# Projections of q and k in a 16-head attention from high and low fp32r parts

## The edit

Each weight and each input of q and k is kept as two fp32r parts, high and low. A projection of one row group is then three products, high by high, low by high and high by low, each over all 128 output columns, instead of two fp32 matmuls of 64 columns. The input is split by GpSimd, for each row of the batch; the weights are loaded and split once, ahead of the stage, through the tiles of the probabilities. Only the weights of v stay loaded as they were.

```diff
+        def qk_products(row, k, bk, r, start, stop):
+
+            c = (WK, WK, WQ, WQ2)[k]
+            for i, (w, xx) in enumerate(((w_hi, x_hi), (w_lo, x_hi), (w_hi, x_lo))):
+                ins = nc.tensor.matmul(bank[:, bk, :], w[r, row, c:c + P], xx[r, cols(k % 2, HALF)],
+                                       start=start and i == 0, stop=stop and i == 2)
+            return ins
+
         def project(pe, pi, k, bk):
...
-            if pi == 0 and k < 2:
-                pe.wait_ge(m_xT, k + 1)
-            elif row == 0 and k == 0:
-                pe.wait_ge(g_free, chunk_at(b - 1, 29) + 1)
+            if k == 0:
+                pe.wait_ge(w_low, PAIRS // 2)
+            if k < 2:
+                pe.wait_ge(x_low, k + 1)
             if k < 4:
-                c = (WK, WK, WQ, WQ2)[k]
-                for h in range(2):
-                    ins = nc.tensor.matmul(bank[rows(h), bk, :], wqkv_sb[:, row, c + h * HD:c + (h + 1) * HD], xT_c[:, cols(k % 2, HALF)],
-                                           start=True, stop=True)
+                ins = qk_products(row, k, bk, slice(0, P), True, True)
...
             if k < 4 and t == 0:
-                c = (WK, WK, WQ, WQ2)[k]
-                for h in range(2):
-                    ins = nc.tensor.matmul(bank[rows(h), bk, :], wqkv_sb[rows(r), row, c + h * HD:c + (h + 1) * HD],
-                                           xT_c[rows(r), cols(k % 2, HALF)], start=first, stop=not first)
-                ins.then_inc(c_phalf if first else c_proj, 1)
+                qk_products(row, k, bk, rows(r), first, not first).then_inc(c_phalf if first else c_proj, 1)
...
+        def w_split_vector(v):
+
+            for i in range(PAIRS // 2):
+                w = slice(2 * i, 2 * i + 2)
+                v.wait_ge(load_w[i], 16)
+                nc.vector.tensor_copy(w_hi[:, w, :], raw_weights(i)).then_inc(w_high, 1)
+                v.wait_ge(w_high, i + 1)
+                nc.vector.tensor_tensor(w_lo[:, w, :], raw_weights(i), w_hi[:, w, :].bitcast(F32), ALU.subtract).then_inc(w_low, 1)
+
+        def x_split_gpsimd(p, b, h):
+
+            if b == 0:
+                hold(p, m_xT, h + 1)
+            else:
+                hold(p, g_free, chunk_at(b - 1, 28 + h) + 1)
+                hold(p, c_proj, 6 * (PAIRS * b - 1) + 3 + h)
+            c = cols(h, HALF)
+            nc.gpsimd.tensor_copy(x_hi[:, c], xTs[b % 2][:, c]).then_inc(x_high, 1)
+            p.wait_ge(x_high, 2 * b + h + 1)
+            nc.gpsimd.tensor_tensor(x_lo[:, c], xTs[b % 2][:, c], x_hi[:, c].bitcast(F32), ALU.subtract).then_inc(x_low, 1)
...
         def c_gpsimd(p):
+            for h in range(2):
+                x_split_gpsimd(p, 0, h)
             c_gather(p, 0, range(2))
             for b in range(B - 1):
                 c_scatter(p, b)
+                for h in range(2):
+                    x_split_gpsimd(p, b + 1, h)
                 c_gather(p, b + 1, range(2))
...
             for b in range(1, B):
                 load_slots(sp, b, b - 1)
+                if b == B - 1:
+                    w_load(sp)
                 store_slots(sp, b, b - 1)
```

More of the change, by code:

```diff
@@ L65, in bass_hybrid @@
         xT = sb("xT", [P, S])
-        xT_r = sb("xT_r", [P, S])
         ident = sb("ident", [P, P])
@@ L88, in bass_hybrid @@
         bvv_sb = sb("bvv_sb", [P, PAIRS, P])
-        wqkv_sb = sb("wqkv_sb", [P, PAIRS, 4 * P])
+        wv_sb = sb("wv_sb", [P, PAIRS, P])
         xslots = nc.dram_tensor("xslots", [B * SLOTS, P], F32, kind="Internal").ap()
@@ L137, in bass_hybrid @@
         c_ctx, c_out, c_res = sem("c_ctx"), sem("c_out"), sem("c_res")
+        load_w = [sem(f"load_w{i}") for i in range(PAIRS // 2)]
+        w_high, w_low, x_high, x_low = (sem(n) for n in ("w_high", "w_low", "x_high", "x_low"))
         m_xhat, m_tr, m_xT = (sem(n) for n in ("m_xhat", "m_tr", "m_xT"))
@@ L279, in over_e, with logits_tensor @@
             return t.unsqueeze(2).to_broadcast([P, T, E])
-        def logits_tensor(pe, m, n):
+        def logits_tensor(pe, m, n, xT_r):
             pe.wait_ge(ln_xT, 2 * n + 2)
@@ L349, in beside @@
                 if e == 5:
-                    logits_tensor(pe, m, n)
+                    logits_tensor(pe, m, n, xT_r)
                 if e == E:
@@ L526, in bass_hybrid @@
         xT_hi, xT_lo = (sb(n, [P, S], F32R, stack=stage_a) for n in ("xT_hi", "xT_lo"))
+        xT_r = sb("xT_r", [P, S], stack=stage_a)
         wa_sb = sb("wa_sb", [P, P + 2 * INNER], stack=stage_a)
@@ L703, in bass_hybrid @@
         xTs = [xT, sb("xT1", [P, S], stack=stage_c)]
+        x_hi, x_lo = (sb(n, [P, S], F32R, stack=stage_c) for n in ("x_hi", "x_lo"))
+        w_hi, w_lo = (sb(n, [P, PAIRS, WV], F32R, stack=stage_c) for n in ("w_hi", "w_lo"))
         SC = [(0, 1), (2, 3)]
@@ L754, in project @@
                         ins = nc.tensor.matmul(bank[rows(h), bk, cols(t)], xT_c[:, cols(8 * (k - 4) + 2 * t + h, HD)],
-                                               wqkv_sb[:, row, WV:WV + P], start=True, stop=True)
+                                               wv_sb[:, row, :], start=True, stop=True)
             ins.then_inc(c_proj, 1)
@@ L761, in project_piece @@
             xT_c, bk = xTs[b % 2], PJ[0]
-            if row == 0 and k == 0 and t == 0:
-                pe.wait_ge(g_free, chunk_at(b - 1, 29) + 1)
+            if row == 0 and k < 2 and t == 0:
+                pe.wait_ge(x_low, 2 * b + k + 1)
             if k < 4 and t == 0:
-                c = (WK, WK, WQ, WQ2)[k]
-                for h in range(2):
-                    ins = nc.tensor.matmul(bank[rows(h), bk, :], wqkv_sb[rows(r), row, c + h * HD:c + (h + 1) * HD],
-                                           xT_c[rows(r), cols(k % 2, HALF)], start=first, stop=not first)
-                ins.then_inc(c_phalf if first else c_proj, 1)
+                qk_products(row, k, bk, rows(r), first, not first).then_inc(c_phalf if first else c_proj, 1)
             if k >= 4:
@@ L772, in project_piece @@
                     ins = nc.tensor.matmul(bank[rows(h), bk, cols(t)], xT_c[rows(r), cols(8 * (k - 4) + 2 * t + h, HD)],
-                                           wqkv_sb[rows(r), row, WV:WV + P], start=first and t == 0, stop=not first and t == 3)
+                                           wv_sb[rows(r), row, :], start=first and t == 0, stop=not first and t == 3)
                 if t == 3:
@@ L958, in chunk_piece @@
                     for h in range(2):
-                        ins = nc.tensor.matmul(bank[rows(h), bk, t * E:(t + 1) * E], xT_r[rows(r), cols(2 * t + h, HD)], wr_sb[rows(r), :],
+                        ins = nc.tensor.matmul(bank[rows(h), bk, t * E:(t + 1) * E], xsT[rows(r), cols(2 * t + h, HD)], wr_sb[rows(r), :],
                                                start=first and t == 0, stop=not first and t == T - 1)
@@ L995, in chunk_scalar @@
             if kind == "xr":
-                nc.scalar.activation(xT_r[:, cols(i, HALF)], src, ACT.Copy).then_inc(g_free, 1)
+                nc.scalar.activation(xsT[:, cols(i, HALF)], src, ACT.Copy).then_inc(g_free, 1)
             elif kind == "ln":
@@ L1046, in xhat_vector, with raw_weights, w_load @@
             ins.then_inc(done, 1)
+        def raw_weights(i):
+            return prob[i // 2][i % 2][:, 0:2 * WV].rearrange("p (a c) -> p a c", c=WV)
+        def w_load(sp):
+            hold(sp, a_res, 2 * (B + 1))
+            for i in range(PAIRS // 2):
+                sp.dma_start(raw_weights(i), wqkv[:, 2 * i:2 * i + 2, 0:WV]).then_inc(load_w[i], 16)
+        def w_split_vector(v):
+            for i in range(PAIRS // 2):
+                w = slice(2 * i, 2 * i + 2)
[13 more added lines that the diff above has]
+            nc.gpsimd.tensor_tensor(x_lo[:, c], xTs[b % 2][:, c], x_hi[:, c].bitcast(F32), ALU.subtract).then_inc(x_low, 1)
         def c_norm_vector(v, step, b, piece):
@@ L1379, in _ @@
             sp.dma_start(w2_sb[:], w2.rearrange("e (c p) n -> p e c n", p=P)).then_inc(load_f, 16)
-            sp.dma_start(wqkv_sb[:], wqkv).then_inc(load_c, 16)
+            sp.dma_start(wv_sb[:], wqkv[:, :, WV:]).then_inc(load_c, 16)
             sp.dma_start(bqk_sb[:], bqk).then_inc(load_c, 16)
@@ L1456, in _ @@
             c_scalar(a)
-            ln_scalar(a, 2 * B, xT_r, LN_ROUTE)
+            ln_scalar(a, 2 * B, xsT, LN_ROUTE)
             probs_scalar(a, B)
@@ L1482, in _ @@
                         c_norm_vector(v, step, 0, piece)
+                    w_split_vector(v)
                 if k > 1:
@@ L1508, in _ @@
             ln_tensor(pe, 2 * B, xhat_r, LN_ROUTE)
-            logits_tensor(pe, B, 2 * B)
+            logits_tensor(pe, B, 2 * B, xsT)
             positions(pe, B)
```

## The computation

```python
q = jnp.einsum('bsd,hpd->bhsp', x, q_w) + q_b
k = jnp.einsum('bsd,hpd->bhsp', x, k_w) + k_b
v = jnp.einsum('bsd,hpd->bhsp', x, v_w) + v_b
scores = jnp.einsum('bhqp,bhkp->bhqk', q, k) / jnp.sqrt(jnp.float32(P))
attn = jax.nn.softmax(scores, axis=2)
ctx = jnp.einsum('bhqk,bhkp->bqhp', attn, v)
out = concat @ l_w.T + l_b
```

## The kernel as it stood

| what | before |
|---|---|
| device time, median of 3 | 1590.96 us (1589.64 to 1591.48) |
| the profiled execution, and its span | 1589.26 us, 1587.5 us |
| PE busy; weight loads; VectorE; ScalarE; GpSimd | 1456.7; 952.8; 1041.6; 895.5; 270.0 us |
| share of the chain that ended last, on PE | 83% |
| projection of q and k (L767), 992 matmul records | 254.4 us busy, 590 ns each |
| VectorE, subtraction with fp32r output, 128x512 (L235) | 0.69 us each |

### Profiler output for the unedited kernel

The page is one execution under the profiler, slowest core; times in us unless marked ns, Lnnn a source line. Parts: engine busy times, 40 slices in busy tenths (PEclk is TensorE's granted clock), DMA queues, the critical chain, the costliest instruction groups (busy, mean ns, idle before and its releaser), DMA issues.

```text
span 1587.5 us, 42465 instructions
## 1 busy us (share of the span) xinstructions
PE 1456.7 (92%) x18264; PEld 952.8 (60%) x18264; DVE 1041.6 (66%) x2187; ACT 895.5 (56%) x1697; POOL 270.0 (17%) x295
## 2 busy tenths in 40 slices
PE   6588988999999999999999999999999999999441
PEld 6587884556666655566666565666665556666340
DVE  6755846888665578886556788755668876556501
ACT  3334646656666666666666656666666566665120
POOL 3216452103000030120000402100013030000344
PEclk9699999999999999999999999999999999999765
DMA  8402112101000010010001111100011111000111
GB/s 232 166 26 64 43 49 61 24 18 45 15 15 16 16 52 20 23 40 15 15 15 32 41 33 35 37 15 15 16 36 36 28 32 32 15 15 2 37 54 56
DMA packets 46026, 61.18 MB, mean 39 GB/s; under 512 B 6915, under 2 KB 33952, under 8 KB 45712
## 3 DMA queue, kind: packets, MB, share of 16 engines
q1 hardware_dynamic: 36208, 39.57, 9.1%
q0 software_dynamic: 9632, 18.91, 4.2%
HBM read 23.83 MB, written 20.97 MB: 28 GB/s over the span
## 4 chain that ended last, share of the span: by engine, by line
PE 83%; DMA 5%; POOL 4%; issue 4%; DVE 3%; ACT 1%; SPq 0%; POOLq 0%; ACTq 0%; DVEq 0%
PE bank L841 28%; PE bank L849 28%; PE bank L767 6%; PE bank L782 4%; PE bank L772 4%; PE bank L979 3%; PE bank L975 3%; POOL xslots L500 3%; PE bank L312 2%; PE bank L323 2%; PE bank L936 1%; DMA slots_sb<-xslots 1%; DMA w_sb<-in_w 1%; DMA yslots<-xhat_r 1%; PE bank L619 1%
## 5 line engine op out<-in xcount | busy, mean ns | idle before, releaser
L878 ACT ACTIVATE prob<-bank,nmx 128x1024 f32<-128x1024 f32 x512 | 565.6, 1109 | 372.5 <-DVE nmx L869 372.5
L869 DVE TENSOR_REDUCE nmx<-bank 128x1 f32<-128x1024 f32 x512 | 602.8, 1219 | 224.5 <-PE bank L841 223.8
L849 PE MATMUL bank<-prob,vsc 64*64 64x512 f32 x4096 | 668.3, 591 | 0.1
L841 PE MATMUL bank<-q,k 64*64 64x512 f32 x2048 | 500.7, 593 | 4.2 <-ACT prob L878 3.2
L841 PE MATMUL bank<-q,ks 64*64 64x512 f32 x2048 | 449.9, 591 | 0.1
L849 PEld LDWEIGHTS bank<-prob,vsc 64*64 64x64 f32 x4096 | 236.2, 133 | 144.0 <-issue 106.0
L767 PE MATMUL bank<-xT,wqkv_sb 64*64 64x512 f32 x992 | 254.4, 590 | 0.0
L1336 POOL DMA_INDIRECT yg<-yslots,row_ring x80 | 80.1, 1001 | 808.4 <-PE bank L841 621.0
L841 PEld LDWEIGHTS bank<-q,ks 64*64 64x64 f32 x2048 | 129.1, 133 | 79.2 <-issue 41.3
L841 PEld LDWEIGHTS bank<-q,k 64*64 64x64 f32 x2048 | 133.7, 132 | 69.6 <-issue 45.7
L782 PEld LDWEIGHTS bank<-wl_sb,ctxT 64*64 64x64 f32 x1984 | 109.8, 133 | 47.8 <-PE bank L782 29.4
(11 more groups left out here) (215 smaller groups left out, 1558.7 us busy)
## 6 DMA issues: line engine op xcount, KB each, us to landing
ks<-k SPq DMA_DIRECT2D x64, 256.0 KB, 3.7
slots_sb<-xslots SPq DMA_DIRECT2D x8, 640.0 KB, 4.6
yslots<-slots_sb SPq DMA_DIRECT2D x8, 640.0 KB, 3.9
xslots<-xhat_r POOLq DMA_DIRECT2D x5, 512.0 KB, 7.4
yslots<-xhat_r POOLq DMA_DIRECT2D x5, 512.0 KB, 13.0
w_sb<-in_w SPq DMA_DIRECT2D x1, 2048.0 KB, 9.2
wqkv_sb<-in_wqkv SPq DMA_DIRECT2D x1, 2048.0 KB, 18.7
xslots<-xhat_r,row_s POOLq DMA_INDIRECT x128, 2.2
```

The source lines that it names most:

```text
L841: ins = nc.tensor.matmul(bank[rows(c), SC[h][n], :], kk[r, cols(2 * j + c, HD)], qst[pi % 2][r, cols(n, HALF)], start=True, stop=True)
L849: ins = nc.tensor.matmul(bank[rows(h), CX[n], :], vsc[s][rows(r), rows(h)], prob[g % 3][h][rows(r), cols(n, HALF)], start=(j == 0 and firs ...
L869: nc.vector.tensor_reduce(nmx[:, 2 * s + h:2 * s + h + 1], bank[:, SC[h][0]:SC[h][0] + 2, :], mybir.AxisListType.XY, ALU.max, negate=True) ...
L878: nc.scalar.activation(prob[g % 3][h][:].rearrange("p (n c) -> p n c", c=HALF), bank[:, SC[h][0]:SC[h][0] + 2, :], ACT.Exp, bias=nmx[:, 2 ...
```

## Measured

The edit cost 11.3% of the run time.

The kernel after takes 1769.5 us (median; 1767.25 to 1772.21), against 1590.25 us for the kernel before on the same chip: a ratio of 1.113, with a 95% interval from 1.1116 to 1.114, 179 us more. The profiled execution has a span of 1766.1 us.

A forecast was written before the change was run, and what follows sets the result against it. TensorE was taken to set the pace in head attention, at 4.29 us a projection step. From 1591 us, 18 us of gain was subtracted and 3 us for the later start added: 1576 us, range 1563 to 1596.

The forecast's parts named there:

- three fp32r products take about 0.68 us: 0.18 us less in each group: Head attention's q/k projections: three products at 0.22 to 0.23 us replace 0.858 us; 124 steps give 22 us at most.
- the softmax would take 0.07 back: Steps without routing or expert work: scores need the previous step's exponentials, so only 0.11 us gained each (64 steps, 7 us).
- strict order of the matmuls: Projection steps: other row group waits until third product has begun; 4.34 us a step, about 1600 us; slower overall 0.15.
- keep the full gain: Some 60 head attention steps with a chunk of other work are longer and should give 0.18 us each, 11 us.
- The later start of the stage: First projection waits for GpSimd's copy and subtraction of 128x512; with splitting of weights on VectorE, 3 us allowed.
- the gain of 18 us: Head attention's projection steps together: 7 us from 64 plain steps and 11 us from some 60 with a chunk.

## Review

### Why the prediction was wrong

The main cause of the measured outcome: the new products address a tile of 64x128, both column groups of a row group, in the midst of fp32 matmuls in 64x64 tiles, and TensorE did not run the two kinds side by side. In the trace no 64x64 matmul starts between such products in any of the 124 projection steps, where before the two row groups worked at the same time, and each change from one tile size to the other, four in a step, costs 0.18 us more. With the kernel before changed in this one thing, fp32 projections in a 64x128 tile instead of two of 64x64, the time went from 1590.2 to 1807.7 us. With the changed kernel's products put back into 64x64 tiles, in bf16, it was 1572.7 us.

The step that failed was "three fp32r products take about 0.68 us: 0.18 us less in each group". The 0.68 us is right: in the trace the products follow each other every 0.23 us. What failed is the silent part, that they would still be hidden behind the other row group as the fp32 matmuls were. The forecast took the pace from a stage in which all matmuls were 128x128 and the overlap from one in which all were 64x64, and none of the rows it rests on shows a mixture of the two. In a plain step, one without a chunk of routing or expert work woven in, such full overlap would give 4.11 us (4.29 less 0.18; the forecast counted on 4.18, as the softmax would take 0.07 back); measured are 5.53. Of the 1.42 us above 4.11, 0.69 us is that each row group's three products now run alone (six in a row of 0.23 us, where three would be seen), and 0.72 us, what is left of 5.53 after 3.43 for the fp32 work and 1.38 for the six products, are the four borders, that is changes of tile size, 0.18 us each on average. The same rest, 0.71 us, came out with a single product in place of the three and with fp32 in 64x128, so it goes with the change and not with the products between.

The Trainium skill has it in "TensorEngine Tiling (Array Packing)", section "Key Properties": "Changing tiling mode (not just tile) drains the TensorE". This case's trace agrees: each change cost 0.18 us, and no matmul of the one size started among those of the other. That the array runs empty in this time is the page's account; the trace, where the ends of matmuls are modelled, shows only the later starts.

The rival named in the prediction, strict order of the matmuls with 1600 us, was not the cause either. Where all tiles are 64x64 the array does run ahead: in the kernel with bf16 products in 64x64 tiles the context's matmul starts 0.20 us before the third product, which stands ahead of it in the program. With the 64x128 products the other row group did wait, as the rival said, but for all three products of both groups and with a cost at each change: 1.24 us a step where the rival had 0.05. Its direction was right, for another reason, and it foresaw some 10 us where 179 came. The range (1563 to 1596 us) had no room for a loss of overlap.

The steps with a chunk of routing or expert work were expected to keep the full gain. They lost more than the plain ones. A step with a part of the experts' first layer took 4.84 us before (482.14 to 486.98), with the chunk's pieces (L975) starting together with the projection (L767):

```profile
482.14 0.59 PE L841 MATMUL bank<-q,k 64*64 64x512 f32 x1
...
484.72 0.30 PE L975 MATMUL bank<-xsT,w_sb 64*64 64x160 f32 x1
484.72 0.59 PE L767 MATMUL bank<-xT,wqkv_sb 64*64 64x512 f32 x1
...
486.98 0.59 PE L841 MATMUL bank<-q,k 64*64 64x512 f32 x1
```

Such a step took 6.33 us after. In this timeline of the kernel after, the chunk's pieces (L980) have to stand on both sides of the products:

```profile
518.47 0.65 PE L846 MATMUL bank<-q,k 64*64 64x512 f32 x2
...
521.23 0.30 PE L980 MATMUL bank<-xsT,w_sb 64*64 64x160 f32 x2
521.71 0.50 PE L744 MATMUL bank<-x_hi,w_hi 64*128 64x512 f32 x1
...
522.60 0.35 PE L980 MATMUL bank<-xsT,w_sb 64*64 64x160 f32 x2
...
524.80 0.65 PE L846 MATMUL bank<-q,k 64*64 64x512 f32 x2
```

They used to run in one row group while the projection ran in the other. Summed by the starts of the score matmuls, the 64 plain projection steps grew from 276.7 to 359.6 us, 1.30 us each, and the 60 with a chunk from 298.3 to 388.3 us, 1.50 us each; the other steps of the stage make up the remaining 3 us.

Two terms were well sized. The later start of the stage was put at 3 us. The first score matmul came at 246.80 instead of 243.50 us, but executions differ by as much in what lies ahead: with only the fp32 projections in 64x128 tiles, which changes nothing before it, it came at 246.2. From the last transpositions ahead of the stage to the first score matmul it is 7.6 us in the kernel before and 7.5 in that one, 10.2 in the kernel after and 10.6 in the changed kernel with the fp32 matmuls put back in, all splitting kept: 2.6 to 3.1 us for the splitting. That last kernel took 1591.8 us against 1590.2, 1.6 us more in the median. And the gain of 18 us is what the bf16 products in 64x64 tiles showed: their stage ran from 246.2 to 1452.6 us, 1206.4 us against 1224.5 before, 18.1 us less. By steps, the plain ones gained 0.10 us each, where 0.11 was forecast because the softmax would take a part, and those with a chunk 0.21 us, where it was 0.18. So the arithmetic of one-pass products held for bf16 once the tile was 64x64. That run used parts of 16 bits, not fp32r, so it stands in for the change only as far as pace and overlap go; whether fp32r in 64-column tiles would do the same wasn't tried.

That a change of data type costs time is not excluded for fp32r in the same way as for bf16. But fp32 alone in the 64x128 tile shows the full loss, and in the first stage fp32r and fp32 matmuls of the same 128x128 tile follow each other without a gap (last fp32r product at 190.43 us, first fp32 transposition at 190.55, the pace of the products before), and the cost of a change came out alike with fp32r (0.72 us) and fp32 (0.71 us) in the 64x128 tile, so little is left for it to explain.

### What to carry to other kernels

Before merging or splitting matmuls in a stage that lives on several tiles at once, look at the tile of the new instruction, not only at its passes: here one other tile size cost twice, by the time it ran alone and by 0.18 us at each change. Where another size can't be avoided, that price per change speaks for gathering its matmuls in few long stretches rather than two short ones in each step, which wasn't tried here; the time alone would remain. A pace read in one tile size and an overlap read in another don't add up; test the mixture with a change of the tile alone, as was done here with fp32 projections in a 64x128 tile.

### What the runs showed of the hardware

No weights were loaded ahead across a change of tile size. At all 496 changes between 64x64 and 64x128, in the kernel after as in the ones with fp32 and with a single product in 64x128, the load began no more than 0.002 us before its matmul, after up to 0.81 us without a load; in the kernel before, a projection's load began 0.43 us ahead in the median. The first product of a group took 0.34 us to the next start, where the next took 0.23. That is probably part of the 0.18 us that a change costs.

Fewer passes don't make up for the changes of tile size: one fp32r product in place of three saved 0.93 us a step (5.53 to 4.60), and the step was still 0.31 us longer than with two full fp32 matmuls for each row group (4.29).

After the wait for GpSimd's split at the start of the stage (its subtraction of 128x512 took 1.26 us each), the products of the first pair followed each other at 0.43 us instead of 0.23. The view of stretches of the kernel after (start and end, length, busy time and count of TensorE, its weight loads, VectorE, ScalarE and GpSimd, granted clock, DMA share, GB/s):

```profile
235.00:241.00 6.00, 3.79 (x28) 3.11 (x26) 1.33 (x6) 3.42 (x7) 3.69 (x4) 1.00 0.20 63
241.00:244.90 3.90, 3.84 (x9) 2.61 (x9) 0.00 (x0) 1.37 (x2) 0.01 (x1) 0.56 0.36 100
245.00:250.00 5.00, 3.79 (x48) 2.04 (x48) 3.42 (x4) 2.75 (x3) 0.00 (x0) 1.00 0.31 81
```

From 241.0 to 244.9 us the granted clock was 0.56 on average, so most of that stretch ran at the lower of the two levels, 1.2 GHz, after TensorE had waited 1.39 and 0.88 us for the split and been busy 3.79 of 6.00 us; from 245 us on it was 1.00 again. Nine products there cost about 0.2 us each more; they and the two waits are both part of the later start of the stage. In the kernel before, TensorE had no such wait ahead of its first projections, and its clock stayed at 1.00:

```profile
237.00:243.50 6.50, 5.53 (x51) 2.92 (x49) 1.38 (x2) 5.07 (x8) 0.00 (x0) 1.00 0.65 184
```
